# Dense attention and a transformer block on eight cores: contexts of the next row of queries placed 4.2 units behind the last, projection parts weighted by place, input laid out per block, first norm in five tasks

**Trace summary.** How to read it: one execution, slowest core, us unless ns; L and a number is a source line. 1 busy time by engine, 2 the same in 40 slices (tenths; PEclk the granted TensorE clock), 3 DMA queues, 4 the chain that set the end, 5 groups by cost and what they waited for, 6 DMA issues and landing times.

```text
span 2242.4 us, 30431 instructions; the slowest of 8 cores (2219.9 to 2242.4 us)
## 1 busy us (share of the span) xinstructions
PE 1924.1 (86%) x9153; PEld 814.5 (36%) x9336; DVE 993.4 (44%) x1648; ACT 951.6 (42%) x1137; POOL 579.1 (26%) x615
## 2 busy tenths in 40 slices
PE   6778777777776659989998999999999999899997
PEld 2222222222232234344344344444434434434443
DVE  2544444444446644442542533443444454353522
ACT  0345455544553324713733552452471372464210
POOL 3322222422214123321422431311322131142100
PEclk9889888988888979999999999999999999999998
DMA  8222254622416465788688676456545635633753
GB/s 122 48 47 46 41 84 104 111 40 38 95 61 160 135 175 160 155 188 197 166 186 205 181 182 192 160 160 193 171 131 171 191 127 171 188 117 109 197 151 102
DMA packets 118382, 306.14 MB, mean 137 GB/s; under 512 B 15698, under 2 KB 20562, under 8 KB 115508
## 3 DMA queue, kind: packets, MB, share of 16 engines
q1 hardware_dynamic: 105156, 232.22, 32.9%
q0 software_dynamic: 13072, 71.97, 20.3%
HBM read 325.75 MB, written 67.63 MB: 175 GB/s over the span
## 4 chain that ended last, share of the span: by engine, by line
PE 68%; DVE 13%; issue 7%; ACT 6%; DMA 5%; SPq 0%; POOL 0%; DVEq 0%; ACTq 0%; POOLq 0%
PE PS L845 22%; PE PS L866 10%; PE PS L639 6%; PE PS L755 5%; PE PS L578 4%; PE PS L620 3%; PE PS L743 3%; PE PS L801 3%; PE PS L574 2%; PE PS L816 2%; DMA M<-wfB 2%; PE PS L729 2%; PE PS L706 2%; DVE M L966 2%; PE PS L783 2%
## 5 line engine op out<-in xcount | busy, mean ns | idle before, releaser
L845 PE MATMUL PS<-M 128*128 128x512 bf16 (+1 forms) x2672 | 652.1, 383 | 20.1 <-DMA M<-wfB 9.9
L1193 ACT ACTIVATE M<-PS,DS 128x1024 bf16<-128x1024 f32 (+1 forms) x288 | 298.7, 1066 | 271.0 <-DVE PS L943 215.6
L845 PEld LDWEIGHTS PS<-M 128*128 128x128 bf16 (+1 forms) x2752 | 259.2, 99 | 323.8 <-issue 57.6
L866 PE MATMUL PS<-M 128*128 128x512 bf16 (+1 forms) x1373 | 336.7, 382 | 2.2 <-issue 0.3
L639 PE MATMUL PS<-M 128*128 128x512 bf16 (+3 forms) x623 | 195.1, 415 | 115.9 <-DVE M L966 111.5
L1145 DVE SCALAR_TENSOR_TENSOR M<-PS,COL,M 128x512 bf16<-128x512 f32 (+1 forms) x176 | 131.1, 748 | 367.3 <-PE PS L845 297.1
L1489 POOL TENSOR_TENSOR M<-M,MSK 128x256 bf16<-128x256 bf16 (+1 forms) x152 | 139.0, 914 | 331.7 <-ACT M L1295 331.3
L1295 ACT ACTIVATE M<-PS,LMX 128x1024 bf16<-128x1024 f32 (+3 forms) x152 | 158.7, 1044 | 109.4 <-PE PS L783 107.3
L866 PEld LDWEIGHTS PS<-M 128*128 128x128 bf16 (+1 forms) x1408 | 136.8, 98 | 168.1 <-issue 33.0
L578 PE MATMUL PS<-M 128*128 128x512 bf16 x491 | 159.5, 422 | 22.4 <-DMA M<-xT 19.1
L1473 POOL TENSOR_TENSOR M<-M 128x512 bf16<-128x512 bf16 x64 | 71.3, 1119 | 373.0 <-DVE M L1065 315.7
(11 more groups left out here) (111 smaller groups left out, 2225.3 us busy)
## 6 DMA issues: line engine op xcount, KB each, us to landing
M<-wfB SPq DMA_DIRECT2D x520, 256.0 KB, 3.4
wfB<-wfH POOLq DMA_DIRECT2D x64, 512.0 KB, 7.6
M<-wlB SPq DMA_DIRECT2D x64, 512.0 KB, 4.3
wlB<-wlH POOLq DMA_DIRECT2D x16, 512.0 KB, 7.2
M<-boH POOLq DMA_DIRECT2D x16, 512.0 KB, 11.1
M<-TrigH SPq DMA_DIRECT2D x8, 1024.0 KB, 7.0
x1spill<-M SPq DMA_DIRECT2D x16, 512.0 KB, 2.7
xmid<-M SPq DMA_DIRECT2D x16, 512.0 KB, 5.3
```

What stands on the lines that cost most here:

```text
L845: mm = e.matmul(out, w[:, c, 0:rows], v.HN[n % 2][:, c, :], start=c == 0, stop=c == 7)
L866: mm = e.matmul(k.bank(i // 2, i % 2), v.MC[0:rows, kk, 128 * i:128 * i + 128], w[0:rows, kk % 2, :], start=kk == 0, stop=kk == 21)
L1193: e.activation(v.A[:, n % 7, :, lo:512], s[:, :, lo:512], AF.Exp, bias=v.bias[p % 2][:, u.qt:u.qt + 1]).then_inc(*k.s.prob.tick(n))
```

**Timings so far.**

| what | value |
| --- | --- |
| time, median of 3 runs | 2243.74 us |
| profiled execution, its own time | 2244.21 us |
| its span (slowest core; all cores 2219.9 to 2242.4) | 2242.4 us |
| TensorE (PE) busy | 1924.1 us, 86% |
| VectorE (DVE) busy | 993.4 us, 44% |
| ScalarE (ACT) busy | 951.6 us, 42% |
| GpSimd (POOL) busy | 579.1 us, 26% |
| DMA traffic | 306.14 MB, mean 137 GB/s |
| chain that ended last | PE 68%, DVE 13%, issue 7%, ACT 6%, DMA 5% |

**Task.**

```python
# dense attention, 16 heads of 64, causal
q, k, v = heads(x @ Wq), heads(x @ Wk), heads(x @ Wv)
scores = (q @ k.T) * R[clip(abs(i - j), 0, 16)]
attn = softmax(where(causal, -inf, scores) / sqrt(64))
x = layernorm(x + (attn @ v) @ Wo + bo)                 # the first norm
# two layers of local attention (window 512, 8 heads) and gated feed-forward
for l in range(2):
    h = shift_token(x)
    q, k = rotary(l2norm(q(h)) * qs, l2norm(k(h)) * ks)
    x = x + local_attention(q, k, v(h)) @ wo[l]
    h = layernorm(shift_token(x)) * g + b
    a, g = split(h @ w1[l] + b1[l])
    x = x + (a * gelu(g)) @ w2[l] + b2[l]
y = layernorm(x0 + x)                                  # residual of the block, then the norm
```

**Patch.** It moves tasks in the list, and it changes the layout of one input. The next row's first X comes 4.2 units behind the last X of the row before, not 2.4, and the second and third step of "CD" 0.7 and 1.3 units behind it, not 0.9 and 1.9. The parts of the projections are no longer strewn evenly: a unit without contexts has the weight 1.9, each of four units behind it 0.6, the others 1. In the first norm the inverse root (L1R) and ScalarE's application (L1A) get tasks of their own, so that statistics, root, shift, application and store stand at 0, 1.3, 2.1, 2.8 and 4.0 behind the first of them; OP tasks are spaced by 1.5 in place of 1.1 from chunk 6 on, and those of the last chunk stand 10 to 11 later. The transposed input arrives as four blocks in each of which a partition's 16 KB are contiguous.

```diff
-        d["xT"] = np.ascontiguousarray(x[b].T)
+        d["xB"] = np.ascontiguousarray(x[b].T.reshape(8, 128, 4, 512).transpose(2, 1, 0, 3))
...
+ROW_GAP = 4.2
...
     context, free = D0, D0
+    weight = [1.0] * NG
...
         if u.last:
             for i in range(3):
-                put(context + (0.1, 0.9, 1.9)[i], "CD", n, i)
-            free = context + 2.4
+                put(context + (0.1, 0.7, 1.3)[i], "CD", n, i)
+            free = context + ROW_GAP
+            for j in range(int(context - D0), int(free - D0)):
+                weight[min(j, NG - 1)] = 1.9
+            for j in range(int(free - D0), int(free - D0) + 4):
+                weight[min(j, NG - 1)] = 0.6
...
+        span = weight[NU * (p - 1):NU * (p - 1) + 33]
+        filled = [sum(span[0:j]) / sum(span) for j in range(34)]
         for i, entry in enumerate(items):
             if entry:
                 (kind, a, b), part = entry
-                at = base + 0.55 + 32.0 * i / len(items)
+                share = i / len(items)
+                j = max(j for j in range(33) if filled[j] <= share)
+                at = base + 0.55 + j + (share - filled[j]) / (filled[j + 1] - filled[j])
...
-    put(start + 38.6, "LDS", 0, 15)
-    put(start + 38.7, "AB", 0, 15)
+    put(start + 46.6, "LDS", 0, 15)
+    put(start + 46.7, "AB", 0, 15)
...
             if ch < 4:
-                at = D0 + 7 * NU + 9 + 1.2 * g
+                at = D0 + 7 * NU + 9.5 + 1.0 * g
             elif ch < 6:
                 at = D0 + 7 * NU + 22 + 2 * (g - 8)
             elif ch < 15:
-                at = start + 22.05 + 1.1 * (g - 12)
+                at = start + 22.05 + 1.5 * (g - 12)
             else:
-                at = start + 44 + g - 30
+                at = start + 54 + 2 * (g - 30)
             put(at, "OP", 0, ch, dh)
         put(at + 0.2, "L1S", 0, ch)
-        put(at + 0.9, "L1N", 0, ch)
-        put(at + 1.8, "L1O", 0, ch)
+        put(at + 1.5, "L1R", 0, ch)
+        put(at + 2.3, "L1N", 0, ch)
+        put(at + 3.0, "L1A", 0, ch)
+        put(at + 4.2, "L1O", 0, ch)
...
-        elif t.kind == "L1S":
+        elif t.kind == "L1R":
             scalar_first_root(k, e, v, t.i)
-        elif t.kind == "L1N":
+        elif t.kind == "L1A":
             scalar_first_apply(k, e, v, t.i)
...
-    xv = k.xT.rearrange("(a p) t -> p a t", p=128)
...
         e.dma_start(out=v.XB[:, :, 512 * b:512 * b + 512],
-                    in_=xv[:, :, 512 * b:512 * b + 512]).then_inc(*ld.tick())
+                    in_=k.xB[b]).then_inc(*ld.tick())
...
-    k.xT, k.xN = dram("xT", [DM, S]), dram("xN", [S, DM])
+    k.xB, k.xN = dram("xB", [4, 128, 8, 512]), dram("xN", [S, DM])
```

**Effect.** The edit saved 4.1% of the run time.

The changed kernel took 2151.72 us, the median of 4 runs (2147.54 to 2153.36), against 2243.39 us of the kernel before in the same session (2236.57 to 2245.89): a ratio of 0.9593, 95% interval 0.9568 to 0.9618. The forecast was 2145 us in a range of 2112 to 2190.

What follows compares the result with a forecast made beforehand. TensorE was taken to bound the dense attention, not by work alone but also by idling until VectorE has normalized each row. Sum: 2243.7 - 90 + 12 - 18 - 3 = 2145 us, range 2112 to 2190.

Steps and rivals of the forecast that it cites:

- The wait falls by 90 us: Dense attention's row ends: TensorE's wait for VectorE's normalization ahead of contexts was to fall from 111.5 to about 20 us.
- The scores' wait for ScalarE grows by 12 us: Dense attention: with contexts lagging up to eight units and seven buffers, scores' wait, 13.8 us, was to grow by about 12.
- The clock gives 18 us: Dense attention: with idle time gone, the granted clock rises a few hundredths, minus 18 us on 480 us busy time.
- The first norm gives 2 us, and its late last store may hold back the feed-forward: Stretch 700 to 800 us: looser first-norm tasks may give 5 us, last store stands close to feed-forward; net minus 2.
- The input layout gives at most 1 us: Input's first wait, 19.1 us: the new layout moves the same bytes, so no more than minus 1 us.
- It ends slower, at about 2255 us, if the seven buffers fill: Dense attention: buffers full at short rows make scores wait, late store delays first feed-forward; about 2255 us, slower chance 0.04.

**Why the prediction was right, and which of its terms were off.**

The forecast was 2145 us, and 2151.72 us was measured. **The main cause** is the one it named: at the end of each row of queries TensorE used to stand still until VectorE had normalized that row, 111.5 us in all, and with the next row's contexts 4.2 units behind and projection work moved into the gap this wait is 2.2 us. With the dense part of the change and the new input layout alone, the first norm left as it was, the kernel took 2153.6 us, 0.9613 of the kernel before, against 0.9593 for the whole change. The gap and the weights are both needed: with the gap put back to 2.4 units the ratio is 0.9773 and the wait 77.5 us; with the gap kept and the projection parts strewn evenly it is 0.9727. The third piece, the closer steps of the normalization, was not tried at its old places, and still later places made the kernel faster.

That 2145 and 2151.72 lie so close is in part luck. The forecast took 78 us of standing still out of the dense attention (90 less 12) and 18 us of busy time; measured were 48 and 42 us. Two misses of opposite sign nearly cancel.

**"The wait falls by 90 us."** It fell by 109.3 us. The forecast set 7.8 us of work in the gap against a chain of 7.3 us from a row's last context to the next row's first. The chain was misread in the trace of the kernel before: it was counted from the context at 418.38 us, which is not the row's last. The last one starts at 420.05 us, and VectorE's first step of the normalization (L953) comes right behind it:

```profile
420.05 0.59 PE L639 MATMUL PS<-M 128*128 128x512 bf16 x2
...
421.04 1.46 DVE L953 STREAM_TRANSPOSE M<-PS 64x512 f32<-64x512 f32 x2
...
424.58 1.41 DVE L966 TENSOR_TENSOR M<-PS,M 64x512 bf16<-64x512 f32 x2
...
426.24 1.01 PE L639 MATMUL PS<-M 128*128 128x512 bf16 x2 [4.24 <-DVE M L966]
```

From its end to the next row's first context it is 5.6 us. VectorE's part, from the first transpose to the end of the normalization, took 4.8 to 7.0 us over the 31 row ends, 5.5 us in the mean. So by the forecast's own reckoning the gap was filled with more to spare, and this wait all but vanished. It also fits the evenly strewn parts, for which 7.3 us gave 60 us of waiting and 20.3 were measured: 4.9 us of work against 5.6 leave 0.7 us at 31 row ends, 22 us. It does not fit the gap of 2.4 units, where 4.4 us of work against 5.6 would leave 37 us and 77.5 were measured. An average over row ends is too coarse there: by the kernel's list, seven of the 31 gaps hold no projection part at all.

**"The scores' wait for ScalarE grows by 12 us."** This is the term that was mis-sized most, and its reason was wrong. It grew by 38.5 us, from 13.8 to 52.3. The forecast had VectorE and ScalarE busy for 49 and 47 of 100 us and took from this that neither would become the limit; their busy time hardly changed (VectorE 291 and 290 us, ScalarE 320 and 319 us in the dense window), and still VectorE's order made TensorE wait. The prediction gave as reason that the contexts lag by up to eight units behind the scores with seven buffers. The trace shows another: with the scores running on through the gap, the table multiplication of a unit near the diagonal falls behind the normalization in VectorE's fixed order (at one row end its scores were ready at 460.4 us, and it began at 464.58 us), the exponential comes late and the scores two units on wait 3.3 us. Placing the normalization's second and third step at 1.9 and 2.5 units, so that this multiplication comes first, cut the wait to 18.3 us and the kernel to 0.9542 of the time before, although ScalarE then waited longer for free buffers, 38.4 us in place of 21.2.

**A term that was missing.** The projections wait about 20 us for VectorE to empty their PSUM bank (7.6, 6.3 and 5.8 us), because the weights crowd them into the gap, where VectorE also normalizes. With even strewing the same waits came to 4.4 us.

**"The clock gives 18 us."** The mechanism held and the size was too small. On a core whose records are whole in both traces, TensorE's busy time in the dense attention fell by 42 us, from 491.2 to 448.9, at a granted clock of 0.86 and then 0.93. This made up for the two terms above. So of the 90 us by which the dense window shrank, 48 are time in which TensorE stood still before, and 42 are the same matmuls at a higher mean clock. How that works shows at a row end of the changed kernel where TensorE stood still for 3.31 us:

```profile
399.23 1.04 PE L590 MATMUL PS<-M 128*128 128x512 bf16 x4
403.57 0.61 PE L632 MATMUL PS<-M 64*128 64x512 bf16 x2 [3.31 <-ACT M L1205]
404.12 1.03 PE L590 MATMUL PS<-M 128*128 128x512 bf16 x2
...
407.31 1.91 PE L651 MATMUL PS<-M 128*128 128x512 bf16 x4
...
410.50 0.59 PE L590 MATMUL PS<-M 128*128 128x512 bf16 x2
```

Four matmuls of 512 columns take 1.04 us ahead of the wait; behind it two take 1.03 us and four take 1.91 us, and by 410.50 us two take 0.59 us again. The granted clock was 0.57 from 403.5 to 410.5 us and 1.00 from there to 414 us. So most of the stretch behind the wait ran at 1.2 GHz and the others at 2.4 GHz. The Trainium skill describes these two states of TensorE's clock and that activity releases the slower one ("TensorE: Matmul & The Clock Gate", section "Part 1: The HAM clock gate (the "warmup" mystery)"); the rows above agree.

**"The first norm gives 2 us, and its late last store may hold back the feed-forward."** Right in its net, 2.9 us in the means, and both sides were larger. As means over the cores, the looser tasks took 14.4 us from the stretch between dense attention and feed-forward (138.4 to 124.0), and the tail, everything from the first feed-forward matmul on, grew by 11.5 us (1401.8 to 1413.3). What was late in the feed-forward was its weights, not the buffer that the forecast named. Their loads stood in SyncE's order behind the store of the last chunk of 128 tokens, which waited 11.7 us for ScalarE. They then took 25.6 us to land, where it was 11.6 us before the change, and TensorE waited 16.3 us for them. With the last chunk's tasks 9 to 10 units earlier, and the output projections ahead of them spaced by 1.1 again, the wait was gone, the tail was 1401.1 us and the ratio 0.9520. How much of the wait was the place in the order and how much the slow landing is not shown.

**"The input layout gives at most 1 us."** The first wait for it went from 19.1 to 18.9 us, and the number of DMA packets stayed at 118382: no effect that can be told from noise.

**"It ends slower, at about 2255 us, if the seven buffers fill."** That outcome was given without a sum, and its condition came about only in small part: in the changed kernel ScalarE waited 21.2 us for contexts to free a buffer.

What stays open: how the 42 us of busy time divide among single waits, and why the late weights needed 25.6 us to land. Nor were the later steps and the earlier last chunk put together.

**What to carry to other kernels.**

When TensorE must wait at each turn of a loop for another engine to finish with its last result, put other work of TensorE into that place. Here it paid twice: 48 us of idle time, and 42 us because the matmuls behind it then ran at the higher clock more of the time. In a list that fixes every engine's order, a task moved on one engine changes what stands in front of what on the others, so look at the second engine of each chain (here VectorE at the row end) for short urgent tasks that have fallen behind long patient ones. Look for them in the waits "for" the engine at the end of that chain: ScalarE was named in the scores' wait, but VectorE's order caused most of it: moving two VectorE tasks cut it from 52.3 to 18.3 us.

**What the runs showed of the hardware.**

One wait of 3.3 us of TensorE was followed by some 6 us at the lower clock level, in which four matmuls of 512 columns took 1.91 us in place of 1.04. The clock's share of the gain, 42 of 90 us, was more than twice the 18 us expected. Laying the input out so that each partition reads 16 KB in one run changed neither the packets nor the landing of the four loads (median 30.8 us before, 30.5 after).
